# Adjacency tiles of a two-layer graph kernel: two keys packed to 16 bits and turned by DMA, with interleaved node order and three buffers

### What is the reference?

```python
# layer 0: graph attention
h = relu(layernorm(x))
mx = einsum('nf,hfd->hnd', h, W)
logits = (mx . a_origin)[:, :, None] + (mx . a_dst)[:, None, :]
attn = softmax(where(adj > 0, logits, -inf))     # the a_origin term cancels
x = x + einsum('hij,hjd->hid', attn, mx)
# layer 1: masked attention, adj with the diagonal set to 1
h = relu(layernorm(x))
q, k, v = h @ Wq, h @ Wk, h @ Wv
atts = softmax(q @ k.T / 8 - 1e16 * (1 - max(adj, I)))
x = x + (atts @ v) @ Wo
```

### What does the change do?

Nodes are taken in another order: tile 2a + b holds nodes 256a + 2p + b on partition p, for loads and stores of x, adjacency rows and output. VectorE makes bf16 bytes of 64.0 for an edge, and packs two neighbouring keys to one 16-bit number (second x 256 + first). ScalarE's queue issues two DMA transposes a tile, SBUF to SBUF, each of 128 x 1024 16-bit numbers. The turned data is read as fp8, with every second byte: block k is `[k // 2, :, k % 2]`. TensorE's transposes, their PSUM banks and ScalarE's copies are gone. The turned tile has three buffers in place of two; the loops are set in place after TensorE has used the two blocks of the tile's own pair of rows, which now come first, and the store follows. The gathering is written out for all tiles instead of looped, for TensorE, VectorE, ScalarE and SyncE. The masks of the second layer are read at a stride of two bytes too.

```diff
+            def turn(n, h):                                    # ScalarE
+                b = n % AB
+                act.wait_ge(c_pack, CH * n + CH // HALVES * (h + 1))
+                if n >= AB:
+                    act.wait_ge(c_mm, 2 + n - AB + 1)
+                    act.wait_ge(adjt_out[b], 16 * (n // AB))
+                per = NT // 2 // HALVES
+                nc.scalar.dma_start(turned[:, b, h * per:(h + 1) * per, :], packed[:, h, :], transpose=True).then_inc(turned_in[b][h], 16)
...
-                dve.wait_ge(c_tr, CH * n + c + 1)
-                nc.vector.tensor_scalar(adjb[:, c, :], adjf[:, c, :], 0.0, EDGE, ALU.is_gt, ALU.mult).then_inc(c_cast, 1)
+                if CH * n + c >= 2:
+                    dve.wait_ge(c_pack, CH * n + c - 1)
+                nc.vector.tensor_scalar(edges[:, c % 2, :], adjf[:, c, :], 0.0, float(EDGE_BYTE), ALU.is_gt, ALU.mult).then_inc(c_cast, 1)
+            def pack(n, c):
+                h, at = c // (CH // HALVES), c % (CH // HALVES)
+                if n and at == 0:
+                    dve.wait_ge(turned_in[(n - 1) % AB][h], 16 * ((n - 1) // AB + 1))
+                dve.wait_ge(c_cast, CH + CH * n + c + 1)
+                pairs = edges[:, c % 2, :].rearrange("p (n w) -> p n w", w=2)
+                nc.vector.scalar_tensor_tensor(out=packed[:, h, at * (CW // 2):(at + 1) * (CW // 2)], in0=pairs[:, :, 1], scalar=256.0,
+                                               in1=pairs[:, :, 0], op0=ALU.mult, op1=ALU.add).then_inc(c_pack, 1)
+            def set_loops(t):
+                dve.wait_ge(c_first, t + 1)
+                own = adjt_bytes[:, t % AB, t // 2, :, t % 2]
+                nc.vector.tensor_tensor(own, own, loops[:, :], ALU.max).then_inc(looped, 1)
...
+            for t in range(1, NT):                             # VectorE
+                if t > 1:
+                    set_loops(t)
+                if t + AB < NT:
+                    pack_tile(t + AB)
+                finish_tile(t)
...
-                w = adjt[:, u, k * P:(k + 1) * P]
+                w = adjt[:, t % AB, k // 2, :, k % 2]
...
-            def attend(t, u, last_tile, *how):
+            def attend(t, *how):                               # TensorE
                 pe.wait_ge(c_acc, t + 1)
-                for c in range(CH):
-                    pe.wait_ge(c_adjt, CH + CH * t + c + 1)
-                    settled(pe)
-                    for k in range(c * KC, (c + 1) * KC):
-                        last = gather(u, k, *how)
-                    if c == CH - 1:
-                        last.then_inc(c_mm, 1)
-                    if not last_tile:
-                        transpose_adj(t + 1, c)
+                for h in range(HALVES):
+                    turned_there(t, h)
+                a = t // 2
+                order = [2 * a, 2 * a + 1] + [k for k in range(NT) if k // 2 != a]
+                for n, k in enumerate(order):
+                    last = gather(t, k, n == 0, n == NT - 1, *how)
+                    if n == 1:
+                        last.then_inc(c_first, 1)
+                last.then_inc(c_mm, 1)
...
-                                                mask[:, :, kt, :].unsqueeze(1).broadcast_to([P, 2, TB, P]), ALU.mult).then_inc(p_masked, 1)
+                                                mask[:, :, kt // 2, :, kt % 2].unsqueeze(1).broadcast_to([P, 2, TB, P]), ALU.mult).then_inc(p_masked, 1)
...
-                        last = nc.tensor.matmul(score[buf][cols, e, :], blocker[:, cols], mask_float[:, :, kt, :], start=False, stop=True)
+                        last = nc.tensor.matmul(score[buf][cols, e, :], blocker[:, cols], mask_float[:, :, kt // 2, :, kt % 2], start=False, stop=True)
```

More of the change, by code:

```diff
@@ L30 @@
 U8 = mybir.dt.uint8
+U16 = mybir.dt.uint16
 ALU = mybir.AluOpType
@@ L61 @@
 EDGE_BYTE = 64
+AB = 3
+HALVES = 2
 SB = 3
@@ L113, in graph_layers @@
         adjf = part(work, 0, 16 * KB, F32).rearrange("p (c n) -> p c n", c=CH)
[L114 to L118, removed]
+        edges = part(work, 16 * KB, 4 * KB, BF16).rearrange("p (b n) -> p b n", b=2)
+        packed = part(work, 20 * KB, 4 * KB, U16).rearrange("p (s n) -> p s n", s=HALVES)
+        turned = part(work, 24 * KB, 12 * KB, U16).rearrange("p (b g n) -> p b g n", b=AB, g=NT // 2)
+        turned_bytes = part(work, 24 * KB, 12 * KB, U8).rearrange("p (b n) -> p b n", b=AB)
+        adjt_bytes = part(work, 24 * KB, 12 * KB, U8).rearrange("p (b g n w) -> p b g n w", b=AB, g=NT // 2, w=2)
+        adjt = part(work, 24 * KB, 12 * KB, FP8).rearrange("p (b g n w) -> p b g n w", b=AB, g=NT // 2, w=2)
+        xt = part(work, 36 * KB, 4 * KB, F32).rearrange("p (b n) -> p b n", b=2)
+        att0 = part(work, 42 * KB, 2 * KB, F32)
         wq_sb = part(work, 0, 8 * KB, FP16).rearrange("p (s c n) -> p s c n", s=2, c=FC)
@@ L130, in graph_layers @@
         norm_max = part(wide, 90 * KB, 4 * NB * 8, F32)
-        mask = part(wide, 64 * KB, 16 * KB, U8).rearrange("p (t k n) -> p t k n", t=TB, k=NT)
+        mask_all = part(wide, 64 * KB, 16 * KB, U8).rearrange("p (t k n) -> p t k n", t=TB, k=NT)
+        mask = part(wide, 64 * KB, 16 * KB, U8).rearrange("p (t g n w) -> p t g n w", t=TB, g=NT // 2, w=2)
         qs = [part(wide, at * KB, 2 * KB, FP16).rearrange("p (s n) -> p s n", s=2) for at in (92, 94, 80, 82)]
@@ L135, in graph_layers @@
         prob = part(work, 0, PB * 4 * KB, F32).rearrange("p (b h n) -> p b h n", b=PB, h=2)
-        mask_float = part(wide, 64 * KB, 16 * KB, FP8).rearrange("p (t k n) -> p t k n", t=TB, k=NT)
+        mask_float = part(wide, 64 * KB, 16 * KB, FP8).rearrange("p (t g n w) -> p t g n w", t=TB, g=NT // 2, w=2)
         pool_sum = part(work, 16 * KB, 4 * KB, F32).rearrange("p (h n) -> p h n", h=2)
@@ L150, in graph_layers @@
         vscale = part(work, 44 * KB + 256, 128, F32)
-        diag = sb("diag", [P, 2, P], U8)
         stats = sb("stats", [P, TB, 6], F32)
@@ L196, in graph_layers @@
         adj_in = [sem(f"adj_in{c}") for c in range(CH)]
-        c_cast, c_tr, c_adjt, c_mm, c_acc = (sem(n) for n in ("c_cast", "c_tr", "c_adjt", "c_mm", "c_acc"))
+        c_cast, c_pack, c_first, c_mm, c_acc = (sem(n) for n in ("c_cast", "c_pack", "c_first", "c_mm", "c_acc"))
+        turned_in = [[sem(f"turned_in{b}_{s}") for s in range(HALVES)] for b in range(AB)]
         blocker_ready, flipped, own_exp = sem("blocker_ready"), sem("flipped"), sem("own_exp")
-        loops_ready, diag_made, diag_out = sem("loops_ready"), sem("diag_made"), [sem(f"diag_out{u}") for u in range(2)]
+        loops_ready, looped = sem("loops_ready"), sem("looped")
         xt_in = [sem(f"xt_in{u}") for u in range(2)]
-        adjt_out = [sem(f"adjt_out{u}") for u in range(2)]
+        adjt_out = [sem(f"adjt_out{b}") for b in range(AB)]
         c_den, c_rden, c_att, c_x1, c_stat, c_aggr = (sem(n) for n in ("c_den", "c_rden", "c_att", "c_x1", "c_stat", "c_aggr"))
@@ L262, in projected @@
             return qst[:, idx - PAIRS, s, :]
+        x_rows = x.rearrange("(a p b) d -> a b p d", p=P, b=2)
+        adj_rows = adj.rearrange("(a p b) n -> a b p n", p=P, b=2)
+        out_rows = out.rearrange("(a p b) d -> a b p d", p=P, b=2)
         def settled(engine):
@@ L276, in _ @@
             for g in range(NB):
-                sp.dma_start(nodes[:, g * TB:(g + 1) * TB, :],
-                             x[g * BLK:(g + 1) * BLK, :].rearrange("(t p) d -> p t d", p=P)).then_inc(x_in[min(g, 2 * AHEAD)], 16)
+                sp.dma_start(nodes[:, g * TB:(g + 1) * TB, :].rearrange("p (a b) d -> p a b d", b=2),
+                             x[g * BLK:(g + 1) * BLK, :].rearrange("(a p b) d -> p a b d", p=P, b=2)).then_inc(x_in[min(g, 2 * AHEAD)], 16)
                 if g == 0:
@@ L296, in load_adj, with load_x, store_adjt @@
                 sp.wait_ge(c_cast, CH * n + c + 1)
-                settled(sp)
-                sp.dma_start(adjf[:, c, :], adj[bass.ds(n * P, P), c * CW:(c + 1) * CW]).then_inc(adj_in[c], 16)
-            def load_x(t, u):
-                sp.wait_ge(c_x1, t + 1)
[L302 to L321, removed]
+                sp.dma_start(adjf[:, c, :], adj_rows[n // 2, n % 2, :, c * CW:(c + 1) * CW]).then_inc(adj_in[c], 16)
+            def load_x(t):
+                if t == 1:
+                    sp.wait_ge(b_val, NB)
+                    sp.wait_ge(e_hi, 1)
+                    sp.wait_ge(e_low, 1)
+                sp.wait_ge(c_x1, t + 1)
+                sp.dma_start(xt[:, t % 2, :], x_rows[t // 2, t % 2, :, :]).then_inc(xt_in[t % 2], 16)
+            def store_adjt(n):
+                sp.wait_ge(looped, n + 1)
+                sp.dma_start(adjt_dram[n, :, :], turned_bytes[:, n % AB, :]).then_inc(adjt_out[n % AB], 16)
             def store_x1(t):
                 sp.wait_ge(c_x1, 2 + t + 1)
-                settled(sp)
-                sp.dma_start(x1_dram[bass.ds(t * P, P), :],
-                             nodes[:, bass.ds(t, 1), :].rearrange("p o d -> p (o d)")).then_inc(x1_out, 16)
```

(144 more changed lines are left out.)

### What did one profiled run look like?

How to read it: one execution, slowest core, us unless ns; L and a number is a source line. 1 busy time by engine, 2 the same in 40 slices (tenths; PEclk the granted TensorE clock), 3 DMA queues, 4 the chain that set the end, 5 groups by cost and what they waited for, 6 DMA issues and landing times.

```text
span 2954.3 us, 47251 instructions
## 1 busy us (share of the span) xinstructions
PE 2864.6 (97%) x17712; PEld 1090.0 (37%) x17728; DVE 1920.5 (65%) x2154; ACT 1852.1 (63%) x1800; POOL 1745.5 (59%) x796
## 2 busy tenths in 40 slices
PE   7879999998999899999999999999999999999997
PEld 3335555554444323333333333333333333333332
DVE  7883333333444477768767877786776776777775
ACT  2442222222222388878878887887887887888785
POOL 0200000000222389979988988997987998898895
PEclk9989999999999999999999999999999999999999
DMA  7136555552000200100010010010010001001000
GB/s 217 66 104 231 191 195 190 195 192 94 29 29 29 72 5 5 43 26 4 26 40 8 12 40 19 8 40 26 4 44 26 4 26 40 8 15 40 19 1 22
DMA packets 95094, 176.10 MB, mean 60 GB/s; under 512 B 27728, under 2 KB 44112, under 8 KB 93904
## 3 DMA queue, kind: packets, MB, share of 16 engines
q1 hardware_dynamic: 94928, 173.83, 17.9%
HBM read 127.14 MB, written 46.66 MB: 59 GB/s over the span
## 4 chain that ended last, share of the span: by engine, by line
PE 72%; POOL 16%; DVE 5%; issue 3%; ACT 2%; DMA 1%; SPq 0%; POOLq 0%; DVEq 0%; ACTq 0%
PE bank L1292 20%; PE score L1256 16%; POOL work L514 16%; PE score L1141 15%; PE score L1220 6%; PE score L1270 4%; PE score L1208 3%; PE score L1276 3%; DVE work L1056 2%; PE score L1112 2%; ACT score L693 1%; PE score L1126 1%; PE bank L1126 1%; PE bank L1301 1%; DVE nodes L853 1%
## 5 line engine op out<-in xcount | busy, mean ns | idle before, releaser
L514 POOL TENSOR_TENSOR work<-work 128x1024 f32<-128x1024 f32 x672 | 1584.0, 2357 | 186.9 <-DVE work L1056 103.4
L693 ACT ACTIVATE score<-score,small 128x1024 f32<-128x1024 f32 x1024 | 1183.1, 1175 | 309.0 <-PE score L1256 308.6
L1056 DVE TENSOR_TENSOR work<-score,wide 128x1024 f32<-128x1024 f32 x736 | 884.3, 1221 | 202.6 <-ACT score L693 170.1
L1256 PE MATMUL score<-wide 64*128 64x512 f16 x6144 | 761.2, 378 | 14.0 <-DVE work L1056 11.3
L1292 PE MATMUL bank<-work,nodes 128*64 128x512 f32 x2944 | 732.5, 601 | 0.0
L496 POOL TENSOR_TENSOR wide<-wide 128x512 bf16 (+1 forms) x64 | 66.4, 1039 | 769.7 <-issue 576.1
L1256 PEld LDWEIGHTS score<-wide 64*128 64x128 f16 x6144 | 253.5, 94 | 684.3 <-issue 254.1
L1141 PE MATMUL score<-wide,work 128*128 128x512 f16 x2048 | 487.0, 378 | 13.8 <-DVE wide L857 13.8
L1006 DVE SCALAR_TENSOR_TENSOR work<-score,work 128x1024 f32<-128x1024 f32 x256 | 313.6, 1225 | 209.8 <-ACT score L693 208.8
L692 ACT ACTIVATE wide<-score,small 128x1024 f32<-128x1024 f32 x288 | 347.1, 1205 | 35.4 <-PE score L1270 31.7
L1292 PE MATMUL bank<-wide,nodes 128*64 128x512 f32 x1152 | 295.6, 592 | 0.0
(11 more groups left out here) (114 smaller groups left out, 1815.5 us busy)
## 6 DMA issues: line engine op xcount, KB each, us to landing
work<-in_adj_dram SPq DMA_DIRECT2D x128, 512.0 KB, 4.3
adjt_dram<-work SPq DMA_DIRECT2D x32, 512.0 KB, 5.0
wide<-adjt_dram SPq DMA_DIRECT2D x32, 512.0 KB, 3.4
nodes<-in_x_dram SPq DMA_DIRECT2D x8, 1024.0 KB, 13.1
work<-in_x_dram SPq DMA_DIRECT2D x32, 256.0 KB, 3.6
x_dram<-nodes SPq DMA_DIRECT2D x32, 256.0 KB, 3.8
q_dram<-wide SPq DMA_DIRECT2D x32, 256.0 KB, 2.0
wide<-q_dram SPq DMA_DIRECT2D x32, 256.0 KB, 2.6
```

What stands on the lines that cost most here:

```text
L514: nc.gpsimd.tensor_tensor(pool_sum, pool_sum, prob[:, shared_place(k) % PB, :, :], ALU.add).then_inc(pool_added, 1)
L693: nc.scalar.activation(sc, sc, ACT.Exp, bias=neg_shift, scale=alpha).then_inc(s_exp, 1)
L1056: nc.vector.tensor_tensor(prob[:, place % PB, :, :].rearrange("p h (t n) -> p h t n", t=TB), score[at % SB][:, :, :].rearrange("p h (t n) ...
L1256: last = nc.tensor.matmul(score[buf][:, e, :], keys[rows, ks, r, kt * P:(kt + 1) * P], qs[r][rows, s, :], start=n == 0, stop=n == 2 and kt ...
```

### How long did it take before?

| | |
|---|---|
| time, median of 3 runs | 2953.74 us (2953.61 to 2954.83) |
| the profiled execution: own time, span | 2956.13 us, 2954.3 us |
| TensorE matmuls (PE) busy | 2864.6 us, 97% |
| TensorE weight loads (PEld) busy | 1090.0 us, 37% |
| VectorE (DVE), ScalarE (ACT), GpSimd (POOL) busy | 1920.5, 1852.1, 1745.5 us |
| moved by DMA | 176.10 MB, mean 60 GB/s |
| first and last matmul of the graph layer (L1141) | 180.6 and 706.5 us |
| transposes of the adjacency (L1126) | 1024, from 148.2 to 692.0 us |

### What did the forecast say?

The prediction took TensorE to bound the graph layer: 2953.7 us, less 53 for transposes of tiles 2 to 31, plus 3 for packings before the gathering, gave about 2904 us, range 2894 to 2945.

### Did it help?

New time over old: 0.9917, so faster.

The changed kernel takes 2929.02 us (median of 4 runs, 2927.34 to 2931.93), against 2953.68 us before: a ratio of 0.9917 (95% interval 0.99 to 0.9935), 24.7 us less. That is inside the stated range, but about half of the gain of about 50 us that was forecast. The profiled execution took 2931.93 us, its span is 2930.1 us.

The account below looks back on a forecast made before the run.

Parts of the forecast that it names:

- what TensorE's transposes cost: Graph layer, TensorE: eight transposes cost about 0.44 us, a tile's 32 cost 1.76 us, those of tiles 2 to 31 53 us.
- the middle of the layer: Graph layer from 300 us on: TensorE is the limit; a tile goes from 16.4 to 14.6 us, VectorE needing about 8.
- Weights at a stride of two bytes: Graph layer, TensorE: loading the weights at a stride of two bytes was taken as free.
- The first packings: Before the gathering starts: eight packings stand on a busier VectorE, about 3 us lost.
- even at twice that they fit, and three buffers let them start two tiles ahead: Graph layer: a tile's two DMA transposes move 512 KB, fitting even at twice a plain store's 5.0 us.
- The way to the other side: Graph layer: a tile's two transposes take 18 us and set the pace, 48 us more, 3002 us; slower had chance 0.19.

### Why half of the gain was missing

**Right: what TensorE's transposes cost.** I had taken eight transposes as 0.44 us, a tile's as 1.76, and 30 tiles' as 53 us. From the start of tile 2 to the start of the last key tile the kernel before took 490.0 us (216.5 to 706.5). With the wait before tile 2 removed, by packing that tile earlier, the same stretch took 438.15 us, 51.9 less, and tile 2's own transposes, 1.8 us, lay just before it: 53.7 us.

**Right: the middle of the layer.** VectorE was to need about 8 of 14.6 us a tile; it was busy 8.22 of 14.6 us (400.0 to 414.6). Between 300 and 600 us it waited 0.6 us for transposes, which landed after 4.2 us. Weights at a stride of two bytes left the distance from key tile to key tile at 0.46 us. The first packings were to cost 3 us ahead of the gathering; its first matmul started 0.9 us later (181.6 instead of 180.7). One trace of each doesn't settle that cost: in a kernel that differs from the changed one only behind this point, the same matmul started at 177.8.

**Wrong: "even at twice that they fit, and three buffers let them start two tiles ahead".** The prediction took a tile's two transposes, 512 KB, at up to twice the 5.0 us of a plain store of that size, saw that this is less than a tile's 14.6 us, and counted no wait for them. This took the pace of the middle for the whole layer. Tile 2 had no two tiles ahead of it: VectorE packed it only after the split of the features, at 211 us, and TensorE was through with tiles 0 and 1 at 215.7. The first transposes that were needed at once met a crowd on the DMA engines, the four loads of tile 3, two of x, a store and the first loads of tile 4, and landed 12.7 and 23.4 us after issue. VectorE's packing of tile 3 waited for them, and its division for tile 0, which lets TensorE begin tile 2, stood behind that packing. **This is the main cause: TensorE stood still for 26.75 us before tile 2**, about the 25 us by which the measured 2929.02 us lies above the forecast 2904. With those loads held back (and tile 0 finished before tile 3 is packed) the same two transposes landed in 3.1 us and the wait was 3.9 us; the kernel took 2920.63 us, since the loads now came beside tile 3's transposes and a wait of 12.77 us stood there. With tile 2 packed and turned before the split the wait was 0.44 us and the kernel took 2912.65 us instead of 2929.02, although its gathering began 10.2 us later. Finishing tile 0 before packing tile 3, which changes VectorE's order alone, gained nothing (2932.93 us). Before the change the same spot cost no wait: a tile's transposes were 1.8 us of TensorE's own time, and no DMA stood between the cast and the gathering.

**Not thought of: the clock behind the wait.** After TensorE had stood still, the granted clock was 0.50 in the stretches from 225 to 245 us, the lower of its two levels, 1.2 GHz, and key tiles stood 0.88 us apart until 248.5. From tile 2 to the last key tile this kernel took 441.0 us, against 438.15 in the kernel with tile 2 packed and turned early, without the wait: 2.9 us.

The parts of the two profiled spans (the first and the fourth by way of the kernel with tile 2 packed early) are: transposes gone -53.7, later start +0.9, wait +26.8, clock +2.9, all behind the layer -1.2 (2246.6 against 2247.8 us), together -24.3 us; the spans differ by 2930.1 - 2954.3 = -24.2.

**The way to the other side** that I named, transposes too slow for the pace of every tile, was not the case; between 300 and 600 us TensorE stood still for none of them. Slow transposes cost once, at the start.

### What carries over to other kernels?

When work moves from an engine to the DMA queues, cost it twice: by its rate in the steady loop, and by its latency where the loop starts, with everything that is issued in the same microseconds beside it. In the steady loop here the transposes are issued first and the loads about 4 us behind them (406.3 and 410.35 us), and they land in 4 us; at the start the order is the other way round (loads from 211.8, transposes from 214.4). Making the first tile's input early, where its latency is covered, was worth 16.4 us here (2912.65 against 2929.02); reordering the consumers was worth nothing, since it only moved the wait to the next tile.

### What did the runs show of the hardware that was not expected?

- A transposing DMA of 256 KB landed in 3.1 us alone, in 12 to 13 us beside 2 MB of queued adjacency loads and one load of x, and in up to 23.4 us in the crowd at 216 us. The Trainium skill's "DMA: Bandwidth & Descriptors", section "Issuing engines are not separate DMA queues", says that DMAs started by different engines end on the same 16 DMA engines and interleave there; the traces agree: ScalarE's transposes landed in 3.1 us in place of 12.7 and 23.4 once SyncE's loads were held back. The loads suffered too: two of tile 4's, issued at 217.7 and 218.4 us, took 15.2 and 15.8 us, against a median of 6.4 for such loads in the kernel before between 215 and 240 us, and from 220 to 225 us the full DMA engines moved 106 GB/s, against 399 before the change.
- Per byte a transpose held the DMA engines about twice as long as the other transfers: between 300 and 600 us 10.97 MB took 21.3% of their time, 172 GB/s of busy time, and SyncE's transfers 63.78 MB in 57.8%, 368 GB/s. Alone it was no faster: with the loads held back, tile 2's two transposes moved 0.52 MB in 47.0% of the engines' time from 210 to 215.8 us, 191 GB/s of busy time. The Trainium skill's "Advanced Engine Details and Errata", section "X-Bar Transpose (TRN2)", calls such transposes as fast as regular DMAs; here the measurement differs, and it decides.
- Packing 512 pairs took VectorE 0.684 us, as much as the cast of 1024 elements (0.690 us).
- After TensorE's wait of 26.75 us the granted clock was at its lower level, 1.2 GHz, for the first 6 us of work. After the wait of 3.9 us, with the loads held back, the first two matmuls took 1.01 us in place of 0.59 too; the window from 215 to 220 us showed 0.66 and the next 1.00.
